# Second attention layer: bias addition ahead of the first split, other fillers, and a reordered end

**Profiler page.** The page is one execution under the profiler, slowest core; times in us unless marked ns, Lnnn a source line. Parts: engine busy times, 40 slices in busy tenths (PEclk is TensorE's granted clock), DMA queues, the critical chain, the costliest instruction groups (busy, mean ns, idle before and its releaser), DMA issues. The chain is left out here.

```text
span 1110.8 us, 17693 instructions
## 1 busy us (share of the span) xinstructions
PE 1001.7 (90%) x5424; PEld 715.0 (64%) x5424; DVE 963.5 (87%) x1448; ACT 675.8 (61%) x857; POOL 375.4 (34%) x298
## 2 busy tenths in 40 slices
PE   6767887787579999999998999999979999999997
PEld 4533444444358888888887455555568888888886
DVE  7799999999988999999998986578688999999997
ACT  4779999999735554455445555467435544554444
POOL 2054666667602433334330302011202333433330
PEclk9855555555679999999999997589889999999999
DMA  2000000000138555555530000111138555555531
GB/s 58 1 1 1 1 1 1 1 1 11 40 88 213 148 150 152 155 154 149 152 83 1 0 1 1 22 23 18 27 79 212 147 159 153 149 147 153 159 85 38
DMA packets 50711, 86.94 MB, mean 78 GB/s; under 512 B 20092, under 2 KB 33404, under 8 KB 50556
## 3 DMA queue, kind: packets, MB, share of 16 engines
q1 hardware_dynamic: 50664, 86.34, 30.0%
HBM read 83.33 MB, written 2.98 MB: 78 GB/s over the span
## 5 line engine op out<-in xcount | busy, mean ns | idle before, releaser
L1517 ACT ACTIVATE sg<-ps 128x512 f32<-128x512 f32 x264 | 156.8, 594 | 266.5 <-PE ps L539 264.9
L539 PE MATMUL ps<-xh,whi 128*128 128x512 f32 x528 | 206.6, 391 | 1.3 <-ACT b L1341 1.3
L539 PE MATMUL ps<-xl,whi 128*128 128x512 f32 x528 | 206.2, 390 | 0.0
L539 PE MATMUL ps<-xh,wlo 128*128 128x512 f32 x528 | 206.2, 390 | 0.0
L2341 DVE TENSOR_TENSOR hf<-sg,ps 128x512 f32<-128x512 f32 x264 | 170.4, 684 | 30.9 <-DVE hl L2348 24.7
L1730 POOL CAST whi<-wraw 128x384 fp32r<-128x384 f32 x66 | 66.0, 1000 | 375.2 <-PE ps L539 288.7
L1650 POOL TENSOR_TENSOR rr<-xr,rr 128x2048 f32<-128x2048 f32 x32 | 145.1, 4567 | 124.3 <-ACT rr L1316 71.2
L2348 DVE TENSOR_TENSOR hl<-hf,hh 128x1024 fp32r<-128x1024 f32 x132 | 179.8, 1362 | 0.5 <-DVE hf L2341 0.5
L2353 DVE TENSOR_TENSOR hf<-hf,cbc 128x1024 f32<-128x1024 f32 x128 | 156.9, 1226 | 13.4
L1545 ACT ACTIVATE hh<-hf 128x1024 fp32r<-128x1024 f32 x132 | 139.1, 1054 | 4.3 <-DVE hf L2353 4.3
L1732 POOL TENSOR_TENSOR wlo<-wraw,whi 128x384 fp32r<-128x384 f32 x66 | 117.8, 1785 | 5.3
(11 more groups left out here) (276 smaller groups left out, 1572.2 us busy)
## 6 DMA issues: line engine op xcount, KB each, us to landing
cbc<-routing_coefficients SPq DMA_DIRECT2D x256, 256.0 KB, 3.8
wraw<-in_wexp_dram SPq DMA_DIRECT2D x66, 192.0 KB, 2.7
X<-in_x_dram SPq DMA_DIRECT2D x4, 256.0 KB, 5.2
routing_coefficients<-cT SPq DMA_DIRECT2D x8, 128.0 KB, 2.3
out_dram<-X SPq DMA_DIRECT2D x4, 256.0 KB, 2.9
heads_by_row<-o_all SPq DMA_DIRECT2D x12, 72.0 KB
b_rows<-heads_by_row SPq DMA_DIRECT2D x12, 72.0 KB, 2.6
rope_in<-in_consts_dram SPq DMA_DIRECT2D x1, 512.0 KB, 3.4
```

The lines of the kernel that those rows point to most:

```text
L539: return pe.matmul(o, l, r, start=start, stop=stop, **kw)
L1517: act.activation(sg[c % 2][:, :], bank(4 + 2 * (c % 2)), ACT.Silu).then_inc(s_sg, 1)
```

**Old kernel.**

| what | value |
|---|---|
| time, median of 3 runs | 1112.72 us (1110.15 to 1116.23) |
| profiled execution: its own time | 1112.55 us |
| its span | 1110.8 us |
| PE / DVE / ACT / POOL busy | 90% / 87% / 61% / 34% |
| mean granted TensorE clock | 0.853 of full |
| clock in the slice 666 to 694 us | 0.7 |
| clock in the slice 694 to 722 us | 0.5 |
| clock in the slice 722 to 750 us | 0.8 |

**Reference program.**

```python
x = x + attn_a(layernorm(x))      # distance attention, 16 heads
x = x + ffn(layernorm(x))         # router with 64 experts, 8 per token, and a shared expert
x = x + attn_b(layernorm(x))      # rotary attention, 16 heads of 8, with biases
x = x + ffn(layernorm(x))         # the same experts again

# attn_b
qkv = x @ qkv_w.T + qkv_b         # q and k rotated
attn = softmax(q @ k.T * 8 ** -0.5)
out = (attn @ v) @ proj_w.T + proj_b
```

**Modification.** The bias addition moves from behind the fourth split to ahead of the first. Unit slot V = 20 gets three fillers; the fillers of the last slots are redistributed; the two fillers in each of the first twelve shifted slots stay. The loop over units ends two slots earlier, the last products with v are taken together. Logits and exponentials of the first routing group move by a slot, VectorE takes the first sigmoid ahead of the last shift. The last normalisation is shared by ScalarE and GpSimd, two tiles each, and `route_marked` is cut in two around the last offset.

```diff
-            WAITS_FOR_PATH = {36: 4, 41: 3, 42: 4, 52: 4, 57: 3, 58: 4}
-            TAIL_FILL = {56: 1, 57: 1, 58: 2, 59: 1, 60: 2, 61: 1, 62: 2, 63: 2, 64: 2, 65: 2, 66: 2}
+            WAITS_FOR_PATH = {20: 3, 36: 4, 41: 3, 42: 4, 52: 4, 57: 3, 58: 4}
+            TAIL_FILL = {56: 1, 57: 1, 58: 2, 59: 2, 60: 2, 61: 1, 62: 2, 63: 1, 64: 3}
...
-                for U in range(B * UNITS + 3):
+                for U in range(B * UNITS + 1):
                     V = U + AHEAD
                     b_tiles(U, V)
-                    if U >= 3:
+                    if U == B * UNITS:
+                        pv_b(B * UNITS // 2 - 1, 0)
+                        pv_b(B * UNITS // 2 - 1, 1)
+                    elif U >= 3:
                         pv_b((U - 3) // 2, (U - 3) % 2)
-                    if U in (56, 57):
-                        pe.wait_ge(s_mx, 2 * B * UNITS + U - 57)
-                        logits(1, 0, U - 56)
+                    if U == B * UNITS - 1:
+                        pv_b(B * UNITS // 2 - 2, 1)
+                    elif U == 56:
+                        pe.wait_ge(s_mx, 2 * B * UNITS - 1)
+                        logits(1, 0, 0)
...
             def b_tail_step(U):
 
-                if U == 60:
+                if U == 57:
+                    pe.wait_ge(s_mx, 2 * B * UNITS)
+                    logits(1, 0, 1)
+                elif U == 60:
...
             def last_of_b():
 
+                keep_busy(0, 2)
                 pe.wait_ge(s_bev, 2 * B)
...
                 transposed(3, 2)
+                keep_busy(4, 2)
+                projected(3, 3)
                 pe.wait_ge(s_ores, B + 3)
                 logits(1, 1, 0)
-                projected(3, 3)
                 keep_busy(4, 6)
...
-                f_norm_apply_group(1, 3)
+                f_norm_apply_group(1, 3, range(GTILES // 2))
...
             def samples_b():
 
                 xb = X[:, :, :]
+                pool.wait_ge(s_xn, 2 * GROUPS)
+                pool.tensor_tensor(xb, xb, pb_s[:, :].unsqueeze(1).broadcast_to([P, TILES, P]), ALU.add
+                                   ).then_inc(s_pbx, 1)
                 for k in range(2 * B):
                     max_split(k)
-                    if k == 3:
-                        pool.wait_ge(s_q2, 4)
-                        pool.tensor_tensor(xb, xb, pb_s[:, :].unsqueeze(1).broadcast_to([P, TILES, P]), ALU.add
-                                           ).then_inc(s_pbx, 1)
-                    elif k in (10, 14):
+                    if k in (10, 14):
                         f_norm_apply_b((k - 10) // 4)
                 pool.wait_ge(s_q2, 2 * B)
                 prepare_experts(1)
                 f_norm_apply_b(2)
+                f_norm_apply_b(3, range(GTILES // 2, GTILES))
...
                 x_low(1, 0, 0)
+                marks(1)
+                sigmoids(1, 0, 0)
                 x_low(1, 0, 1)
                 shift(2 * B - 1)
-                marks(1)
-                sigmoids(1, 0, 0)
...
-                route_marked(1)
+                route_marked(1, range(LT // 2))
                 offset(3)
+                route_marked(1, range(LT // 2, LT))
```

More of the change, by code:

```diff
@@ L1068, in f_transposed @@
                 else:
-                    pe.wait_ge(s_fxn, lap(f, i, g))
+                    pe.wait_ge(s_fxn, lap(f, i, g) + (1 if (f, i, g) == (1, 1, 1) else 0))
                 for j in range(GTILES):
@@ L1424, in samples_b @@
                                            ACT.Exp, scale=SCALE_B).then_inc(s_e, 1)
+                    if U == 57:
+                        logit_exps(1, 0, (0,))
                     if (U + AHEAD) % QUAD == 1 and U + AHEAD <= B * UNITS + 1:
@@ L1434, in samples_b @@
                         copy_xT((U - 52) // 4, 7)
-                    elif U in (57, 58):
-                        logit_exps(1, 0, (U - 57,))
+                    elif U == 58:
+                        logit_exps(1, 0, (1,))
                     elif U == 61:
@@ L1716, in samples_b, with f_norm_apply_b @@
                 f_norm_apply_b(2)
-            def f_norm_apply_b(g):
+                f_norm_apply_b(3, range(GTILES // 2, GTILES))
+            def f_norm_apply_b(g, tiles=range(GTILES)):
                 pool.wait_ge(s_foff, GROUPS + g + 1)
-                for j in range(GTILES):
+                for j in tiles:
                     last = pool.tensor_scalar(f_xn[g][:, j, :], X[:, g * GTILES + j, :], rstd[g][:, j:j + 1],
@@ L1893, in step, with tiles @@
                 st.sync()
-            def tiles(op):
-                for j in range(LT):
+            def tiles(op, these=None):
+                for j in these or range(LT):
                     last = op(j)
@@ L1947, in route_masked, with route_marked @@
                 tiles(lambda j: dve.max(r.k8[:, j, :], r.mk[:, j, :]))
-            def route_marked(f):
+            def route_marked(f, these=None):
                 r = route[f]
-                tiles(lambda j: dve.match_replace(r.mr[:, j, :], r.k8[:, j, :], r.mk[:, j, :], -BIG))
+                tiles(lambda j: dve.match_replace(r.mr[:, j, :], r.k8[:, j, :], r.mk[:, j, :], -BIG), these)
             def route_weights(f, i):
```

**Predicted.** TensorE and VectorE's maxima together were taken to bound second-layer attention while TensorE keeps full clock; 2.5 + 14 + 2 = 18.5 us off 1112.7 gave 1094 us, 8 times in 10 between 1087 and 1107.

**After the run.** Change in run time: -1.5%.

The changed kernel takes 1097.05 us in the median (1095.68 to 1098.21, 4 runs) against 1114.13 us of the kernel before (1110.15 to 1116.23, 4 runs): a ratio of 0.985, 95% interval 0.9818 to 0.9883, 17 us less. The profiled execution took 1096.66 us, with a span of 1094.9 us.

The account below looks back on a forecast made before the run.

Parts of the forecast that it names:

- dry spell: Second layer's attention, before the transpose at 680.99: TensorE runs dry behind the queued fifth split; removal gives 2 to 3 us.
- the clock: Five periods from the transpose at 680.99: full clock expected to hold, giving back up to 16.4 us, taken as 14.
- the end: Kernel's end: last normalisation split and halved match_replace about 0.8 us each, shorter loop perhaps 1, against a sigmoid; counted 2 us.
- the three fillers of slot 20: Slot V = 20: the new fillers may cost part of the 16.4 us, one reason for taking 14.
- Where GpSimd does nothing (0.00 us busy from 640 to 644): Ahead of the first split: GpSimd is idle there, so the bias addition can move there; no cost entered in the sum.
- the shared normalisation and the halved marking: Kernel's end: splitting the last normalisation (1.66 us) saves about 0.8 us, the halved match_replace before the last offset about as much.
- The sigmoid ahead of the last shift: Kernel's end: counted against the savings there, within the net 2 us; no size of its own given.
- The way to the other side: Slots after the twelfth: clock falls anyway at another short wait, reordered end adds waits; about 1115 us, slower with 0.05.

**Why the prediction was right, and which of its steps failed.**

The forecast was 1094 us, faster, from a sum of 18.5 us; 17 us were measured. The way and the size are right, but that the size came out so well is in part luck. The sum left out a loss at the start of about 9 us (7.0 us ahead of the first transpose and some 2 behind it), took 2.5 us for a dry spell that was worth 1.8 (0.9 beside the new fillers), and took the clock and the end too small (14 against 17.4 us, 2 against 5.9). These nearly cancel.

**The main cause.** The gain comes from TensorE's clock in the middle of attention b. Before, the bias addition of 4.54 us on GpSimd stood behind the fourth split of the maxima, the fifth split came late, TensorE stood idle 1.68 us ahead of the transpose, and the granted clock fell from 2.4 to 1.2 GHz for some 50 us. The five periods after that transpose took 54.4 us before and 37.0 us after: a gain of 17.4 us. The prediction read this from the profile, with 38.0 us of the next five periods as the measure at full clock, and took 14 us for it. That measure was not quite the same work: in the kernels whose clock never fell there, the five periods took 35.6 to 35.7 us. The runs bear the cause out: with the addition moved alone the kernel before went from 1111.0 to 1098.7 us, and the clock held in the middle.

**The dry spell was sized too large.** For TensorE's idle time itself the prediction took 2.5 us beside the clock. From the fourth transpose to the fifth it took 8.8 us before, 7.0 us with the addition first and no fillers, and 7.9 us in the changed kernel: 1.8 us came back, and the fillers took 0.9 of them. Most of the price of the late split was the clock behind it.

**The fillers were misjudged.** The prediction counted the three fillers of slot 20 only as a possible cost, which they are in the changed kernel, with 0.9 us. Put alone into the kernel before, they took it from 1111.0 to 1094.6 us: the split is as late as before, but TensorE's idle time ahead of the transpose is 0.83 us, and the clock stays at 1.00. That is as much as the whole change gave (ratios to the kernel before of 0.986 and 0.985). In the changed kernel, where the addition no longer makes a dry spell, taking them out changes nothing that can be told from the spread of the runs (1096.3 us against 1097.1). So the fall needed both a late split and empty slots, and either remedy is enough.

**The step that failed: a free engine taken for a free place.** "Where GpSimd does nothing (0.00 us busy from 640 to 644)" was true of GpSimd, and not enough. The prediction set nothing in its sum against the new place. There VectorE runs a subtraction of two SBUF tensors that TensorE's next selection waits for. Beside the addition it took 3.54 us instead of 0.68, TensorE stood still for 3.02 us, and the clock was at half from about 644 to 661 us, where it had been full in the kernel before; the first transpose came 7.0 us later. With the addition put back behind the fourth split, and all else of the change kept, the kernel took 1086.8 us, some 10 us less than the changed kernel (9.6 us in the profiled spans); with it behind the first split, beside maxima that are read from PSUM, 1087.9 us. The Trainium skill, "SBUF — State Buffer", section "Who interferes with whom", states that a VectorE instruction with two SBUF inputs contends with a GpSimd instruction that reads SBUF, that the port pair the two share is an exclusive lock, and that the order of issue decides which one blocks. The trace agrees: the subtraction began 1.56 us after the addition and ended 0.55 us after its end. The same section says that reductions never contend on trn2; here two maxima, which read PSUM, took 1.29 us beside the addition, as elsewhere, and no run shows a reduction that reads SBUF there.

**The end was sized too small.** Taken as 2 us, it gave 5.9 us in the traces (49.8 to 44.0 us) and 6.4 us when it was put alone into the kernel before (1104.6 against 1111.0 us). The two terms that the prediction priced, the shared normalisation and the halved marking, are not where it comes from: from the last copy of `o_all` to the coefficients' copy 30.1 us became 29.5, a gain of 0.7 instead of 1.6. The other 5.2 us lie before that. The sigmoid ahead of the last shift, which the prediction booked as a cost, took a reciprocal of 1.75 us out of the way of `b_otok` (the attention's output, which TensorE transposes next); TensorE's wait of 1.86 us for it went, and with it a fall of the clock between about 790 and 797 us. Up to that transpose only 0.6 us were gained, behind it 4.6, of which the half clock is some 3.5, an estimate from its 7 us. That this reordering and not the redistributed fillers or the shorter loop does it is read from the trace; the three were not run apart.

**The way to the other side**, that the clock falls anyway at another short wait and returns no sooner, did not come. In the changed kernel one short fall stands there (0.60 from 712 to 716 us), but it was over in the next stretch, and the five periods took 37.0 us instead of some 35.6; with slot 20 emptied again the clock kept 1.00 from 684 to 730 us.

**What to carry to other kernels.**

A gap on one engine is a place to move work to only if the other engines' work at that moment doesn't meet it: look at who runs beside it, and whether the operands of both are in SBUF. When TensorE's clock falls at a short wait, the time after the fall is the price: here 17.4 us behind an idle time of 1.68. Take away the wait or fill it, and try each alone, since two remedies for one fall don't add and one of them may carry a cost of its own. When an independent piece stands on a late producer's engine just ahead of what TensorE waits for, move it a step earlier even if it seems to delay something else.

**What the runs showed of the hardware.**

- Two kernels that differ by less than a microsecond of idle time parted for about fifty: from 678 to 682 us TensorE busy 2.31 of 4 us was followed by 1.2 GHz until about 732 us, busy 3.16 of 4 us in the same place, with three fillers, by 2.4 GHz up to 730 us. From 684 to 716 us TensorE was busy without a pause at the lower level, and the clock did not come back. The Trainium skill, "TensorE: Matmul & The Clock Gate", section "What's actually happening", says that the throttled state is the default and activity releases it; here being busy alone did not release it in those 32 us.
- Not every fall lasts: one at about 712 us in the changed kernel was over by 716, the one at the start by 661. What ends a fall was not tested.
- GpSimd met VectorE a second time at the end of the changed kernel. Beside GpSimd's split of expert weights (1.00 us, from 798.68 and from 800.21) VectorE's scalar step on the sums took 0.72 us instead of 0.17, and that for the coefficients 1.17 instead of 0.68. Both stand on the chain of waits, and together they take back about 1.0 us of what the shared normalisation and the halved marking gave, which came to 0.7 us and not 1.6.
